# Sorting edges in 8 chunks of columns instead of 26, beside the table products of a graph kernel

## Chip, cores and metric

The kernel runs on one core of a Trainium2 chip. The metric is device time of one execution in microseconds (us), lower is better.

## What is computed

The reference is a two-layer graph network on 3125 nodes with 512 features and 53125 directed edges: graph attention, two linear attentions, two mixtures of experts, and an equivariant message layer. The change touches only the start of layer 0. There the edges are needed in the order of their destination tile (25 tiles of 128 nodes), and every node needs its query, key and value row:

```
K = (x @ Wk + bk).reshape(-1, H, DK)
Q = (x @ Wq + bq).reshape(-1, H, DK)
V = (x @ Wv + bv).reshape(-1, H, DV)
att = jnp.einsum('mhd,mhd->mh', Q[receivers], K[senders]) / np.sqrt(DK)
...
agg = jax.ops.segment_sum(msg, receivers, num_segments=N)
```

## The kernel before

Each stage is a block in which the five engines run their own programs and meet through semaphores; a stage ends when all of its engines are through. The stage in question is `front0`. It does three things.

**Tables.** For each of 25 node tiles n (NT = 25), VectorE normalizes the tile (`norms(n + 1)`, one tile ahead), TensorE transposes it (lines 574, 580), ScalarE copies the transposes out (L537, L545), TensorE makes three products of 12 matmuls together (L610, w = 0, 1, 2 for queries, keys and values), VectorE adds a bias into `rows[:, w]` (L482), and SyncE stores the row block of 256 KB to DRAM (L378). Line 375 stores the transposed tile too, so SyncE issues four stores a tile. There is one buffer `rows[:, w]` for each w: before L482 of tile n may write it, VectorE waits until the store of tile n - 1 has landed (`need(vec, s_store[w], 16 * n)`).

**The sort.** Each edge gets a slot in a table ordered by destination tile. VectorE works the slots out; its steps are woven between the rows of the tables by `order(k)`, with k = 3n + w, which runs just ahead of the L482 of that k. There are 416 columns of 128 edges (ET = 416), taken in chunks of `SORT_W = ET // SORT_C` columns: `place(c)` at k = 19 + 2c (two operations on a tile of 25 x SORT_W, L276 and L279), the second half, here called placed(c), at k = 20 + 2c (a reduction over the 25 groups, L286, and five small operations, L288 to L295). GpSimd then sends one indirect DMA for each column (L423, the scatter): 128 pairs of 8 bytes go to computed rows of the DRAM table `slots`. Ahead of the first column of a chunk it waits for placed(c) of that chunk. Each scatter also waits for the landing of the one 16 before it (SORT_AHEAD = 16, one semaphore for each of the 16).

When all chunks are placed, `reached()` (L300, L303) runs, TensorE adds up its result (`reached_counts`, L591), and `owners` (L307) reads that sum.

**The mixer.** After all 25 tiles, the weights are loaded anew and a loop of 25 tiles follows (`mix`, L629, L638, L647). The stage ends after it, and after the read of the finished slot table (L407, L525).

Of the kernel before, what the change touches and what calls it, by code (L numbers as in the profile page):

```python
# [18 lines left out]
NT = -(-N // P)  # L19
# [24 lines left out]
SN = ST // SB  # L44
SQ = SB // 4
SS = SB // 2
SORT_C = 26
SORT_W = ET // SORT_C
PLACE_STEPS = 8
SORT_AHEAD = 16  # L50
RANKED = 2 + U + NT
BASED = RANKED + 7
PLACED = BASED + PLACE_STEPS * SORT_C
LEAD_STEPS = 5
# [4 lines left out]
def need(eng, sem, value):  # L59

    if isinstance(value, int) and value <= 0:
        return
    eng.wait_ge(sem, value)


def last_tile(n):
    return isinstance(n, int) and n == NT - 1
# [244 lines left out]
def front0(nc, io, keep):  # L312
# [5 lines left out]
    with Stage(nc, "f0") as s:  # L318
# [35 lines left out]
        with nc.Block() as block:  # L354
# [73 lines left out]
            def _(vec):  # L428
# [15 lines left out]
                def order(k):  # L444

                    if k < 2:
                        member(3 + k)
                    elif k < 15:
                        rank(2 * (k - 2))
                        if k < 14:  # L450
                            rank(2 * (k - 2) + 1)
                    elif k == 15:
                        totals()
                    elif k == 18:
                        bases(pcnt[:, 0:NT], pcnt[:, NT:2 * NT])
                    elif 19 <= k < 19 + 2 * SORT_C:
                        if k % 2 == 1:
                            place((k - 19) // 2)
                        else:
                            placed((k - 19) // 2)  # L460
                    elif k == 19 + 2 * SORT_C:
                        reached()
                    elif k == 22 + 2 * SORT_C:
                        owners(pcnt[0:1, 2 * NT:2 * NT + ST])

                norms(0)
# [6 lines left out]
                def tables(i):  # L473
                    for j in range(U):
                        n = U * i + j
                        if 0 < n < NT - 1:
                            norms(n + 1)
                        for w in range(3):
                            order(3 * n + w)
                            vec.wait_ge(s_mm, 3 * n + w + 1)  # L480
                            need(vec, s_store[w], 16 * n)
                            vec.tensor_tensor(rows[:, w, :], acc[w][:], bias[:, w, :], ALU.add).then_inc(s_rows, 1)  # L482
# [82 lines left out]
            def _(pe):  # L565
# [3 lines left out]
                def transposes(n):  # L569
                    pe.wait_ge(s_xn, n + 1)  # L570
                    need(pe, s_xT, n)
                    for c in range(KC):
                        cols = slice(P * c, P * (c + 1))
                        ins = pe.transpose(tpn[:, cols], xn[:, cols], keep.ident[:])
                    ins.then_inc(s_tp, 1)
                    pe.wait_ge(s_xh, n + 1)
                    need(pe, s_xhT, n)
                    for c in range(KC):
                        cols = slice(P * c, P * (c + 1))
                        ins = pe.transpose(tph[:, cols], xh[:, cols], keep.ident[:])  # L580
                    ins.then_inc(s_tp, 1)

                def group_counts():
                    pe.wait_ge(s_up, 32)
                    pe.wait_ge(s_k, RANKED + 1)
                    pe.matmul(pcnt[:, 0:NT], upper[:], sort.total[:], start=True, stop=True)
                    pe.matmul(pcnt[:, NT:2 * NT], ones[:], sort.total[:], start=True, stop=True).then_inc(s_cnt0, 1)

                def reached_counts():
                    pe.wait_ge(s_k, PLACED + 2)  # L590
                    pe.matmul(pcnt[0:1, 2 * NT:2 * NT + ST], ones[0:NT, 0:1], sort.reached[:], start=True, stop=True).then_inc(s_cnt0, 1)  # L591
# [3 lines left out]
                def tables(i):  # L595
                    for j in range(U):
                        n = U * i + j
                        if not last_tile(n):
                            transposes(n + 1)
                        if isinstance(n, int) and n == 6:  # L600
                            group_counts()
                        if n == NT - 1:
                            reached_counts()
                        pe.wait_ge(s_xT, n + 1)
                        for w in range(3):
                            need(pe, s_rows, 3 * (n - 1) + w + 1)
                            if isinstance(n, int) and n == 0:
                                pe.wait_ge(s_w[w], 16)
                            for c in range(KC):
                                ins = pe.matmul(acc[w][:], xnT[:, (0, 1, 0, 1, 2)[j], P * c:P * (c + 1)], W[:, c, D * w:D * (w + 1)],  # L610
                                                start=c == 0, stop=c == KC - 1)
                            ins.then_inc(s_mm, 1)
                tables(0)
                tables(1)
                tables(2)
                with pe.Fori(3, NB - 1) as i:
                    tables(i)
# [2266 lines left out]
```

## Time and profile before

| | us |
|---|---|
| median of three runs | 5439.59 |
| lowest and highest | 5439.23, 5454.58 |
| the profiled execution, its own time | 5439.23 |
| span of its trace | 5437.4 |
| VectorE's wait at L482 from 130 us on, "remote" | 406.9 |
| busy time of the 416 scatters on GpSimd | 404.3 |

The span is the time from the first to the last instruction that the profiler saw. A wait is idle time of an engine with the name of what ended it; "remote" means that it ended with no event of this core's engines beside it, as a landing DMA does when its record is missing. "Issue" is time in which an engine waited for nothing that the profile shows.

### The profile page before, as it was taken

To read this page: it belongs to the slowest core of one execution; us is meant where nothing else is said; L and a number is where in the kernel's file an instruction comes from. 1 tells how busy PE (TensorE), PEld (TensorE's weight loads), DVE (VectorE), ACT (ScalarE), POOL (GpSimd) and SP (SyncE) were. 2 spreads that over 40 slices of the span, in tenths; PEclk is the share of its full clock that TensorE was granted. 3 is DMA by queue.
4 is the path that set the end of the run, shared out by engine and by line. 5 is a ranking of instruction groups with operands and counts; after the bars stand their busy time and mean duration, and the time that the engine had idled before them with its cause. 6 is when DMAs were issued, how large, how long until landed. Compare 5 with 4: busy or idle time off the path is not lost. (4 is left out here: it accounts for less than half of the span.)

```text
span 5437.4 us, 61186 instructions
## 1 busy us (share of the span) xinstructions
PE 4448.5 (82%) x16601; PEld 2321.8 (43%) x16601; DVE 3747.4 (69%) x9502; ACT 2087.3 (38%) x4527; POOL 3070.9 (56%) x2739
## 2 busy tenths in 40 slices
PE   6424379887886888889596869999999999999977
PEld 3212146422222444445464634444444455554543
DVE  6212222487888888877486558888888888888874
ACT  1000012222222333311232646666666666666630
POOL 0766720266665666640033158888888888888810
PEclk9767689888887999999798989999999999999988
DMA  4101031366665666630565678889899898888854
GB/s 147 32 28 36 28 116 46 93 181 181 181 185 145 176 180 180 178 97 24 211 193 181 230 230 205 210 209 214 207 210 214 206 209 207 207 208 203 207 145 142
DMA packets 361842, 881.30 MB, mean 162 GB/s; under 512 B 67295, under 2 KB 119502, under 8 KB 361257
## 3 DMA queue, kind: packets, MB, share of 16 engines
q0 software_dynamic: 216464, 662.10, 48.8%
q1 hardware_dynamic: 132639, 188.67, 10.6%
q10 hardware_dynamic: 12426, 26.88, 1.3%
q8 instruction: 132, 2.16, 0.2%
q14 instruction: 181, 1.48, 0.1%
HBM read 663.42 MB, written 214.45 MB: 161 GB/s over the span
## 5 line engine op out<-in xcount | busy, mean ns | idle before, releaser
L2007 POOL DMA_INDIRECT mid_acc<-m_out,m_il x416 | 747.6, 1797 | 146.9 <-issue 114.9
L723 POOL DMA_INDIRECT s_krow<-mid_att_rows,s_ix x440 | 416.2, 946 | 528.1 <-ACT s_ix L759 307.8
L947 PE MATMUL m_pm<-m_vrow,m_same 128*128 128x512 f32 x880 | 523.4, 682 | 124.9 <-DVE m_vrow L890 83.9
L1997 POOL DMA_INDIRECT m_drow<-mid_drow,m_ig x416 | 464.6, 1117 | 249.9 <-issue 116.7
L423 POOL DMA_INDIRECT mid_slots<-sort_rec,f_row x416 | 404.3, 972 | 295.0 <-DVE f_row L295 163.5
L797 PE MATMUL s_pq<-queries_q,s_same 128*128 x880 | 486.5, 688 | 100.3 <-DVE s_krow L737 52.1
L874 POOL DMA_INDIRECT m_vrow<-mid_att_rows,m_ix x440 | 417.8, 950 | 237.0 <-PE m_pm L948 124.5
L2397 PE MATMUL m_pm<-m_msg,m_same 128*128 128x512 f32 x832 | 472.6, 650 | 56.9 <-DVE m_msg L2091 20.9
L1997 POOL DMA_INDIRECT m_srow<-mid_srow,m_ig x416 | 440.5, 1059 | 126.8 <-issue 122.8
L2389 PE MATMUL m_pws<-m_w,m_hid 32*128 32x512 f32 x832 | 465.4, 639 | 21.9 <-DVE m_hid L2054 13.3
L2390 PE MATMUL m_pwf<-m_w,m_hid 32*128 32x512 f32 x832 | 468.0, 642 | 0.0
L2281 PEld LDWEIGHTS m_pip<-keep_ident,m_drow 128*128 128x128 f32 x2496 | 356.3, 198 | 233.3 <-issue 224.1
L2196 ACT ACTIVATE m_xd<-m_srow,m_sh 128x128 f32<-128x128 f32 x1248 | 404.0, 387 | 0.0
L482 DVE TENSOR_TENSOR f_rows<-f_acc,f_bias 128x512 f32<-128x512 f32 x75 | 51.7, 690 | 490.7 <-remote 406.9
L2281 PE MATMUL m_pip<-keep_ident,m_drow 128*128 128x128 f32 x2496 | 359.7, 282 | 31.4 <-DVE m_drow L2047 26.4
L737 DVE TENSOR_TENSOR s_krow<-s_pq,s_krow 128x512 f32<-128x512 f32 x440 | 300.0, 682 | 117.9 <-PE s_pq L797 53.8
L2089 DVE SCALAR_TENSOR_TENSOR m_msg<-m_x0w,m_sh,m_msg 128x128 f32<-128x128 f32 x1248 | 360.5, 341 | 0.0
L895 DVE TENSOR_TENSOR sums_acc<-sums_acc,m_pm 128x520 f32 x440 | 303.4, 690 | 79.6 <-PE m_pm L948 68.6
L2047 DVE TENSOR_TENSOR m_drow<-m_drow,m_srow 128x384 f32<-128x384 f32 x416 | 229.3, 551 | 181.7 <-DMA m_srow<-mid_srow,m_ig 177.2
L2194 ACT ACTIVATE m_xs<-m_srow,m_sh 128x512 f32<-128x512 f32 x416 | 297.6, 715 | 129.9 <-DVE m_msg L2091 108.2
L890 DVE TENSOR_TENSOR m_vrow<-m_vrow,keep_att 128x512 f32<-128x512 f32 x440 | 303.9, 691 | 21.8 <-issue 21.7
L797 PEld LDWEIGHTS s_pq<-queries_q,s_same 128*128 128x128 f32 x880 | 169.3, 212 | 345.8 <-issue 343.2
(384 smaller groups left out, 8951.6 us busy)
## 6 DMA issues: line engine op xcount, KB each, us to landing
mid_att_rows<-f_rows SPq DMA_DIRECT2D x75, 256.0 KB
mid_ys<-e_y SPq DMA_DIRECT2D x57, 256.0 KB
e_line<-in_src_lines POOLq DMA_DIRECT2D x52, 256.0 KB
m_line<-in_src_lines SPq DMA_DIRECT2D x104, 128.0 KB
m_xT<-mid_xhT SPq DMA_DIRECT2D x100, 128.0 KB
g_a<-mid_acc SPq DMA_DIRECT2D x50, 256.0 KB, 3.5
keep_w<-in_w SPq DMA_DIRECT2D x16, 512.0 KB
s_krow<-mid_att_rows,s_ix POOLq DMA_INDIRECT x440
```

Of the source, the lines that this page charges most:

```text
L423: pool.indirect_dma_start(io["slots"], bass.IndirectOffsetOnAxis(ap=sort.row[:, e:e + 1], axis=0), sort.rec[:, e, :], None,).then_inc(s_pu ...
L723: pool.indirect_dma_start(krow[:, k % SS, :], None, io["att_rows"][1], bass.IndirectOffsetOnAxis(ap=ix[:, k:k + 1], axis=0),).then_inc(s_g ...
L797: pe.matmul(pq[k % 5][:], same[:, j, P * a:P * (a + 1)], keep.Q[:, node[k], :], start=True, stop=True).then_inc(s_mm, 1)
L874: pool.indirect_dma_start(vrow[:, k % SS, :], None, io["att_rows"][2], bass.IndirectOffsetOnAxis(ap=ix[:, k:k + 1], axis=0),).then_inc(s_g ...
L947: pe.matmul(pm[k % 4][:, 0:D], mine, vrow[:, k % SS, :], start=True, stop=True)
L1997: pool.indirect_dma_start(row, None, table, bass.IndirectOffsetOnAxis(ap=ig[:, n, t:t + 1], axis=0),).then_inc(s_g[t % S], 16)
L2007: pool.indirect_dma_start(io["acc1"][k % NACC], bass.IndirectOffsetOnAxis(ap=il[:, t:t + 1], axis=0), out[:, k % R, :], None, compute_op=A ...
L2196: ins = act.activation(xd[:, par, P * c:P * (c + 1)], srow[:, (EU * b + k) % S, P * (4 + c):P * (5 + c)], ACT.Copy, scale=sh[:, t, 1 + c:2 ...
L2281: ins = pe.matmul(pip[:, P * (k % B):P * (k % B + 1)], drow[:, k % SD, P * c:P * (c + 1)], keep.ident[:], start=c == 0, stop=c == 2)
L2389: pe.matmul(pws[k % 2][:], hid[0:HID, par, cols], w_2[0:HID, :], start=True, stop=True)
L2390: pe.matmul(pwf[k % 2][:], hid[HID:2 * HID, par, cols], w_2[HID:2 * HID, :], start=True, stop=True).then_inc(s_wm, 1)
L2397: pe.matmul(pm[:], same[:, k // B % 2, k % B, :], msg[:, k % 2, :], start=True, stop=True).then_inc(s_seg, 1)
```

## The change

SORT_C goes from 26 to 8, so a chunk has 52 columns instead of 16 and there are 8 of them. The last chunk is placed at k = 34 instead of 70, and `reached()` runs at k = 35 instead of 71. The sum on TensorE moves from tile 24 to tile 13, and `owners`, which was at k = 74 (22 + 52), goes to k = 39 (23 + 16). The number of scatters stays at 416.

```
-SORT_C = 26
+SORT_C = 8
 SORT_W = ET // SORT_C
...
-                    elif k == 22 + 2 * SORT_C:
+                    elif k == 23 + 2 * SORT_C:
                         owners(pcnt[0:1, 2 * NT:2 * NT + ST])
...
-                        if n == NT - 1:
+                        if isinstance(n, int) and n == 13:
                             reached_counts()
```

## Rows read from the trace of the kernel before

**Rows 1.** The page: busy time of each engine over the whole span.

```profile
PE 4448.5 (82%) x16601; PEld 2321.8 (43%) x16601; DVE 3747.4 (69%) x9502; ACT 2087.3 (38%) x4527; POOL 3070.9 (56%) x2739
```

**Rows 2.** Windows of the stage: stretch, length, busy time by engine, clock, DMA share, GB/s.

```profile
130.25:730.82 600.57, 236.02 (x571) 110.91 (x570) 132.42 (x310) 35.49 (x85) 404.32 (x416) 0.70 0.11 33
...
740.00:1031.00 291.00, 286.33 (x1400) 190.09 (x1400) 84.29 (x135) 64.08 (x101) 0.00 (x0) 0.99 0.20 67
```

**Rows 3.** Waits from 130 to 731 us: total, times, longest.

```profile
DVE f_rows L482 <- remote: 406.9, 25, 38.6
...
POOL mid_slots L423 <- DVE f_row L295: 163.5, 7, 98.7
```

**Rows 4.** Timeline of VectorE, L482, tiles 13 to 15: start, length, idle before.

```profile
353.46 0.69 DVE L482 TENSOR_TENSOR f_rows<-f_acc,f_bias 128x512 f32<-128x512 f32 x1 [1.65 <-issue]
...
372.60 0.69 DVE L482 TENSOR_TENSOR f_rows<-f_acc,f_bias 128x512 f32<-128x512 f32 x1 [14.95 <-remote]
...
393.60 0.69 DVE L482 TENSOR_TENSOR f_rows<-f_acc,f_bias 128x512 f32<-128x512 f32 x1 [19.22 <-remote]
...
416.00 0.69 DVE L482 TENSOR_TENSOR f_rows<-f_acc,f_bias 128x512 f32<-128x512 f32 x1 [19.87 <-remote]
...
429.43 0.69 DVE L482 TENSOR_TENSOR f_rows<-f_acc,f_bias 128x512 f32<-128x512 f32 x1 [10.06 <-remote]
...
431.69 0.68 DVE L482 TENSOR_TENSOR f_rows<-f_acc,f_bias 128x512 f32<-128x512 f32 x1
```

**Rows 5.** Timeline of GpSimd: scatters 144, 207 and 208 (counted from 0).

```profile
339.29 0.95 POOL L423 DMA_INDIRECT mid_slots<-sort_rec,f_row  x1 [8.25 <-DVE f_row L295]
...
419.89 0.96 POOL L423 DMA_INDIRECT mid_slots<-sort_rec,f_row  x1 [0.30 <-issue]
...
432.05 0.96 POOL L423 DMA_INDIRECT mid_slots<-sort_rec,f_row  x1 [11.20 <-DVE f_row L295]
```

**Rows 6.** Windows around a store that SyncE issues at 373.5 us; columns as in rows 2.

```profile
372.00:375.00 3.00, 0.00 (x0) 0.00 (x0) 1.75 (x3) 0.00 (x0) 2.39 (x3) 0.50 0.24 86
375.00:393.00 18.00, 0.00 (x0) 0.00 (x0) 0.00 (x0) 0.00 (x0) 13.62 (x15) 0.50 0.02 1
```

**Rows 7.** Timeline of TensorE and ScalarE: tile 15's transposes and the copy after them.

```profile
418.11 1.06 PE L580 MATMUL f_tph<-keep_ident,f_xh 128*128 128x128 f32 x4
...
427.28 0.60 ACT L537 ACTIVATE f_xnT<-f_tpn 128x512 f32<-128x512 f32 x1 [67.12 <-remote]
```

**Rows 8.** Timeline of VectorE, L482: further steps while scatters stream.

```profile
158.49 0.69 DVE L482 TENSOR_TENSOR f_rows<-f_acc,f_bias 128x512 f32<-128x512 f32 x1 [10.94 <-remote]
...
295.73 0.69 DVE L482 TENSOR_TENSOR f_rows<-f_acc,f_bias 128x512 f32<-128x512 f32 x1 [8.89 <-remote]
...
306.92 0.69 DVE L482 TENSOR_TENSOR f_rows<-f_acc,f_bias 128x512 f32<-128x512 f32 x1 [9.40 <-remote]
...
488.94 0.69 DVE L482 TENSOR_TENSOR f_rows<-f_acc,f_bias 128x512 f32<-128x512 f32 x1 [35.05 <-remote]
511.34 0.69 DVE L482 TENSOR_TENSOR f_rows<-f_acc,f_bias 128x512 f32<-128x512 f32 x1 [20.07 <-remote]
```

**Rows 9.** Timeline of VectorE, L482: w = 0 of tiles 3 and 4, and the last row.

```profile
72.30 0.69 DVE L482 TENSOR_TENSOR f_rows<-f_acc,f_bias 128x512 f32<-128x512 f32 x1 [1.74 <-PE f_acc L610]
...
85.02 0.69 DVE L482 TENSOR_TENSOR f_rows<-f_acc,f_bias 128x512 f32<-128x512 f32 x1 [1.74 <-PE f_acc L610]
...
727.14 0.69 DVE L482 TENSOR_TENSOR f_rows<-f_acc,f_bias 128x512 f32<-128x512 f32 x1 [2.23 <-PE f_acc L610]
```

**Rows 10.** Groups of VectorE from 130 to 731 us: busy, mean ns, idle before.

```profile
L286 DVE TENSOR_REDUCE sort_pos<-sort_work 128x16 f32<-128x400 f32 x25 | 20.4, 818 | 0.0
...
L276 DVE TENSOR_TENSOR sort_work<-sort_rank,f_base 128x400 f32<-128x400 f16 x25 | 14.1, 565 | 0.0
```

**Rows 11.** Timeline of GpSimd: the first and the last scatter.

```profile
130.25 1.01 POOL L423 DMA_INDIRECT mid_slots<-sort_rec,f_row  x1 [98.72 <-DVE f_row L295]
...
729.85 0.96 POOL L423 DMA_INDIRECT mid_slots<-sort_rec,f_row  x1 [0.30 <-issue]
```

## Prediction

> **What bounds the kernel now.** I read the page first. TensorE is busiest over the span, with 82% [rows 1], but that is a mean over many stages, so the second view is the windows of the one stage that the change touches. From the first scatter to the last, 600.6 us, TensorE is busy 236 us and VectorE 132, at a granted clock of 0.70; in the mixer after it TensorE is busy 286 of 291 us [rows 2]. So up to 731 us the stage is bound by a wait, and after that by TensorE. Whatever ends the tables later moves the mixer and everything behind it by the same amount.
>
> The third view, the waits, names that wait: VectorE idles 406.9 us at L482 in 25 waits, ended by "remote". GpSimd waits for a chunk to be placed 163.5 us in 7 waits, of which 98.7 is the one ahead of the first scatter [rows 3]. L482 can wait for two things: its product, or the landing of the store of the same w one tile earlier. TensorE is mostly idle, so it is the landing.
>
> The fourth view is the timeline of VectorE beside that of GpSimd. While scatters follow one another without a gap, the rows of L482 come at 353.46, 372.60, 393.60 and 416.00, so 19.1, 21.0 and 22.4 us apart. Then they come at 429.43 and 431.69, the latter with no wait at all [rows 4]. What happened between is on GpSimd: the scatter at 419.89 was the last of the 16 columns of its chunk, the next chunk was not placed, and GpSimd paused 11.20 us [rows 5]. So 9.5 us after the last scatter began (419.89 to 429.43), everything that was held landed together. It is not bandwidth: the store issued at 373.5 moves at once (86 GB/s over 3 us are its 256 KB) and the DMA engines are then 2% busy for 18 us [rows 6]; yet the row that needs its landing comes at 429.43. ScalarE sees such a delay too: TensorE's transposes end at 419.2 and the copy that waits for them starts at 427.28 [rows 7]. I don't know the mechanism in full; I forecast from its pattern: **unbroken scatters hold the rows, pauses between chunks release them.**
>
> The Trainium skill ("DMA: Bandwidth & Descriptors", Queues, rings and completion order, HWDGE ordering) has a rule that fits: a transfer's semaphore increment is a strongly ordered write, landing only after every earlier write of that DMA engine, across its queues. By that rule the 8-byte writes of the scatters hold back SyncE's stores' signals, as the trace shows with 56 us from issue to use.
>
> Other stretches of unbroken scatters show the same. Rows come at 488.94, after a wait of 35.05, and at 511.34, after 20.07; the first held row of all is k = 24, at 158.49 [rows 8]. The long wait stands at the first row of a tile, ahead of which a tile has a fourth store (L375). With no scatters, a tile takes 12.72 us (72.30 to 85.02) or 4.24 us a row; the last row is at 727.14 [rows 9].
>
> **The change part by part.**
>
> *Fewer, longer chunks on VectorE.* The two operations of place take 565 ns each on 400 elements, the reduction 818 ns [rows 10]. On 1300 elements they are bounded below by the same times and above by 3.25 times them; L482 takes 690 ns for 512 elements, which gives some 1.1 ns an element and about 1.6 us for each of the two. I take 1.0 us more for each and 1.6 us more for the reduction. VectorE's work in all falls (8 chunks, not 26), but VectorE is busy 132 of 600 us, so that is worth nothing. On the path stands only the first chunk, ahead of the first scatter at 130.25 [rows 11]: +2 us, as part of it hides in VectorE's waits for TensorE there (bounds 0 and 4).
>
> *GpSimd no longer pauses.* 63 scatters took 339.29 to 419.89, 1.279 us each [rows 5]. 416 of them from 132.3 end at 664.4, instead of 731. placed(c) now runs just ahead of row 20 + 2c, so right after row 19 + 2c; at c = 3 that is row 25, needed at 132.3 + 156 x 1.279 = 332 us, and at c = 7 row 33, needed at 598. Row 25 comes near 180 (below), row 33 near 404. So every chunk is ready and no pause is left. GpSimd gains 66 us, and nothing waits for that: the slot table is read after the mixer.
>
> *What is late next: the rows.* With no pause they keep their held pace from row 24, at 158.5, to 664.4 - 1.3 + 9.5 = 672.6 us, so for 514 us. The price of a row is the unknown. From [rows 4] and [rows 8] two rows of a tile come 21 to 22.4 us after the one before, say 21.9, and the first row of a tile some 38 (a wait of 35.05, up to 38.6 in [rows 3], and the work around it): 82 us a tile, 27.3 a row. Then 18 rows pass, up to row 42, and 32 are left. After a release three come close together (4 us), the other 29 at 4.24: 672.6 + 4 + 123 = 800. Before it was 727.1. **+73 us.**
>
> The ends: at 11.2 us a row, the shortest held step (295.73 to 306.92, after two short pauses [rows 8]), 45 rows pass, 5 are left and the end is 685, a gain of 42. At 38.6 a row, 13 pass, 37 are left, and the end is 821, +94. At 19.1, the shortest unpaused step of [rows 4], 26 pass: 766, +39. Three of my rows lie at 21 to 22.4 and the first rows of tiles far above, so I stay at 27.3, and the likeliest's own range is +39 to +94.
>
> *The sum on TensorE and owners.* reached_counts leaves tile 24, where row 74's products waited behind it, and falls into the held stretch at tile 13, where TensorE idles. owners waits for it at k = 39; that wait runs beside the landing that row 39 waits for anyway. If this cover is gone, it costs at most a late wake-up as ScalarE's, 8 us [rows 7]. The gain of a matmul ahead of tile 24 is already in the 4.24 a row. I take zero for both (bounds -5 and +8).
>
> **The sum.** The profiled execution took 5439.23 us, 1.8 more than its span, and stands at the median of the runs, 5439.59. 5439.2 + 73 = **5512 us**. No other stage changes.
>
> **Rivals.**
>
> *Break-even on the held pace* (faster or same). The forecast turns on the step. The end stays at 727 when 35 rows pass in 514 us: 14.6 us a row. Between 13.2 and 16.4 the kernel is within 16 us (0.3%, what a measurement can tell) of before; below 13.2 it is faster, down to -42 (5397). For: steps of 11.2 exist. Against: those two followed pauses of GpSimd, the unpaused ones are 19 and up.
>
> *The rows are not held by the stream* (faster). If the landings were slow for another reason, say the sort's own steps between the rows, fewer steps free them: the rows end near 143 + 18 x 12.72 = 372, the mixer's 291 us (and 13 of loading) run beside the scatters until 676, and the end comes 355 us earlier: 5085. The Trainium skill, same page and section, under Arbitration, says that a DMA engine goes round robin between its queues by packet, so a stream of scatters should not starve the stores; the data of the store at 373.5 bears that out, its signal doesn't. Against: rows pass freely just when GpSimd pauses, with the sort's steps still between them [rows 4, 5].
>
> *A long stream gets worse* (slower). No stream before had over 64 scatters; if what holds the signals piles up, the wait on the landing 16 scatters back binds and the period grows. 10% more is 53 us of stream, in which two rows pass: +73 + 53 - 8 = +118, 5557. Against: in 64 scatters the gap stays 0.30 us [rows 5].
>
> **How the numbers follow.** Forecast (+39 to +94, a little beyond included): 0.66. A longer stream: 0.10. Step near break-even: 0.08. Step below 13.2: 0.08. Rows free: 0.08. So slower 0.76, same 0.08, faster 0.16. The likeliest's own range is 5478 to 5533. The range of 8 in 10 goes down past break-even to 5425 and up to 5560: 0.66 + 0.08 + half of the 0.10 + a fourth of the 0.08.
>
> **What would show it.** Right: the last scatter near 663, GpSimd with no wait for L295 after the first; L482's "remote" wait well over 406.9 us; rows 24 to 42 at 20 to 40 us steps; the last row near 800, and the mixer's 291 us unchanged behind it. L276 and L286 eight times each with 128x1300, about 1.6 and 2.4 us. Wrong: rows at 4 us steps while scatters stream, or GpSimd waiting for L295 still, which would mean that rows passed more slowly than one in 33 us.

## The result and the profile after

The changed kernel took 5536.39 us (median of 4 runs, 5530.07 to 5558.39), the kernel before 5447.09 (4 runs, 5439.23 to 5466.08). The ratio is 1.0166, 95% interval 1.0133 to 1.0199: **slower by 1.7%**, some 90 us, where 72 to 73 were forecast (5512, against a kernel before of 5439.59). The profiled execution has a span of 5516.6 us, 79.2 more than before.

First the page and the windows of the stage after, to be held against [rows 1, 2]. The first window goes from the first scatter to the last.

```profile
PE 4443.1 (81%) x16601; PEld 2318.9 (42%) x16601; DVE 3730.2 (68%) x9358; ACT 2085.2 (38%) x4527; POOL 3103.1 (56%) x2739
```

```profile
132.80:691.60 558.80, 145.44 (x360) 68.77 (x361) 88.31 (x129) 22.87 (x55) 430.50 (x416) 0.63 0.08 22
...
820.00:1100.00 280.00, 276.53 (x1360) 182.28 (x1358) 82.51 (x130) 61.70 (x98) 0.00 (x0) 1.00 0.17 55
```

The scatters now need 559 us instead of 600, and TensorE does only 360 matmuls beside them instead of 571. The mixer is the same block of work as before, only later: from the last row to the slot table it takes 303.8 us, before it took 303.5. The waits from 130 to 731 us, against [rows 3]:

```profile
DVE f_rows L482 <- remote: 441.8, 18, 42.5
...
POOL mid_slots L423 <- DVE f_row L295: 101.4, 1, 101.4
```

GpSimd waits for a chunk once, ahead of the first scatter. VectorE waits longer in fewer waits. Its timeline, against [rows 4, 8], is the more regular one:

```profile
203.24 0.69 DVE L482 TENSOR_TENSOR f_rows<-f_acc,f_bias 128x512 f32<-128x512 f32 x1 [1.13 <-PE f_acc L610]
210.94 0.69 DVE L482 TENSOR_TENSOR f_rows<-f_acc,f_bias 128x512 f32<-128x512 f32 x1 [5.37 <-remote]
219.38 0.69 DVE L482 TENSOR_TENSOR f_rows<-f_acc,f_bias 128x512 f32<-128x512 f32 x1 [7.75 <-remote]
235.47 0.69 DVE L482 TENSOR_TENSOR f_rows<-f_acc,f_bias 128x512 f32<-128x512 f32 x1 [15.39 <-remote]
264.87 0.60 DVE L307 TENSOR_SCALAR keep_owner<-f_pcnt 1x440 int32<-1x440 f32 x1 [26.95 <-remote]
285.87 0.69 DVE L482 TENSOR_TENSOR f_rows<-f_acc,f_bias 128x512 f32<-128x512 f32 x1 [20.40 <-remote]
...
487.47 0.69 DVE L482 TENSOR_TENSOR f_rows<-f_acc,f_bias 128x512 f32<-128x512 f32 x1 [21.71 <-remote]
509.87 0.69 DVE L482 TENSOR_TENSOR f_rows<-f_acc,f_bias 128x512 f32<-128x512 f32 x1 [21.71 <-remote]
...
554.67 0.69 DVE L482 TENSOR_TENSOR f_rows<-f_acc,f_bias 128x512 f32<-128x512 f32 x1 [42.53 <-remote]
...
689.07 0.69 DVE L482 TENSOR_TENSOR f_rows<-f_acc,f_bias 128x512 f32<-128x512 f32 x1 [21.71 <-remote]
719.19 1.89 DVE L482 TENSOR_TENSOR f_rows<-f_acc,f_bias 128x512 f32<-128x512 f32 x3 [27.85 <-remote]
...
796.92 0.69 DVE L482 TENSOR_TENSOR f_rows<-f_acc,f_bias 128x512 f32<-128x512 f32 x1 [2.74 <-PE f_acc L610]
```

Rows run freely to 203 us and then ever slower. From 285.87 on they come in steps of exactly 22.40 us, with 44.80 ahead of the first row of a tile (509.87 to 554.67): 89.6 us a tile. The stream ends at 692 us, three rows follow together at 719, and from there a tile takes 12.7 us. The last row is at 796.92, against 727.14 [rows 9]: +69.8. Nothing of it is given back: the last step of the stage comes 70.2 us later (1100.75 against 1030.60). The other 9 us of the span lie behind this stage, where no instruction was changed.

The scatters, against [rows 5, 11]:

```profile
132.76 1.10 POOL L423 DMA_INDIRECT mid_slots<-sort_rec,f_row  x1 [101.44 <-DVE f_row L295]
134.17 2.21 POOL L423 DMA_INDIRECT mid_slots<-sort_rec,f_row  x1 [0.30 <-issue]
...
690.74 1.80 POOL L423 DMA_INDIRECT mid_slots<-sort_rec,f_row  x1 [0.30 <-issue]
```

Their pace has three stretches, as these windows show (columns as in [rows 2]; the last pair of busy time and count is GpSimd's):

```profile
132.70:203.30 70.60, 60.73 (x160) 28.17 (x160) 63.27 (x89) 10.32 (x25) 55.91 (x49) 0.95 0.22 75
203.30:447.00 243.70, 56.67 (x130) 26.13 (x130) 14.30 (x23) 8.35 (x20) 185.22 (x193) 0.61 0.06 16
447.00:691.60 244.60, 28.04 (x70) 14.48 (x71) 10.84 (x18) 4.21 (x10) 189.40 (x176) 0.56 0.05 13
```

One scatter each 1.47 us up to 203 us, beside the sort's steps of VectorE; each 1.26 up to 447; each 1.40 in the mean from there on, where some take 0.96 us, some 1.10 and one in about 16 some 1.8. Before, they came each 1.29 us from the start (22 up to the first held row).

And the sort's steps on VectorE, against [rows 10]:

```profile
L286 DVE TENSOR_REDUCE sort_pos<-sort_work 128x52 f32<-128x1300 f32 x8 | 22.0, 2756 | 0.0
...
L276 DVE TENSOR_TENSOR sort_work<-sort_rank,f_base 128x1300 f32<-128x1300 f16 x8 | 12.0, 1503 | 0.0
```

### The profile page after: what moved, and what is told of

Read it like the earlier page. It is cut to its first block and busy times, and to the rows that moved or that the text cites. A ratio compares the mean times of both kernels' runs of the same rounds, so it can differ in the third digit from the quotient of the medians.

```text
span 5516.6 us, 61024 instructions
## 1 busy us (share of the span) xinstructions
PE 4443.1 (81%) x16601; PEld 2318.9 (42%) x16601; DVE 3730.2 (68%) x9358; ACT 2085.2 (38%) x4527; POOL 3103.1 (56%) x2739
## 3 DMA queue, kind: packets, MB, share of 16 engines
q14 instruction: 180, 1.47, 0.1%
## 5 line engine op out<-in xcount | busy, mean ns | idle before, releaser
L423 POOL DMA_INDIRECT mid_slots<-sort_rec,f_row x416 | 431.5, 1037 | 229.7 <-issue 128.3
L482 DVE TENSOR_TENSOR f_rows<-f_acc,f_bias 128x512 f32<-128x512 f32 x75 | 51.5, 690 | 553.6 <-remote 441.8
L574 PE MATMUL f_tpn<-keep_ident,f_xn 128*128 128x128 f32 x100 | 20.1, 335 | 448.8 <-issue 405.9
```

The costliest lines, as they stand in the source:

```text
L423: pool.indirect_dma_start(io["slots"], bass.IndirectOffsetOnAxis(ap=sort.row[:, e:e + 1], axis=0), sort.rec[:, e, :], None,).then_inc(s_pu ...
```

## The experiments

Three theories were on the table from the first runs on: A, the stream of scatters holds the landings of SyncE's stores (the prediction's reading); B, it makes each unmet wait of VectorE long, whoever signals; C, the moved sum and owners cost the time. D came out of e4: while scatters stream, TensorE gets through one instruction each 1.40 us. e1 to e8 are single executions, e9 to e12 are timed with three to five rounds.

The runs were made on several chips, and the kernel before took from 5450 to 5482 us beside them, so the table gives places in the trace as well: times within the stage compare from chip to chip. "Slot copy" is the copy of the finished slot table (L525), the last step of VectorE in the stage. All are us.

| run | time, before beside it | first, last scatter | mean period | last row | slot copy |
|---|---|---|---|---|---|
| before | 5447, - | 130.3, 729.9 | 1.445 | 727.1 | 1030.6 |
| changed | 5536, 5447 | 132.8, 690.7 | 1.344 | 796.9 | 1100.8 |
| e1 late owners | 5552, 5474 | 132.3, 690.8 | 1.346 | 797.6 | 1101.3 |
| e2 landing every 16 | 5535, 5474 | 132.7, 710.6 | 1.393 | 775.7 | 1079.0 |
| e3 two in flight | 5531, 5474 | 134.5, 696.9 | 1.355 | 774.8 | 1077.9 |
| e4 scatters after tables | 5638, 5474 | 366.7, 922.3 | 1.339 | 365.1 | 1185.4 |
| e5 half products | 5482, 5479 | 115.7, 674.9 | 1.347 | 721.1 | 1025.0 |
| e6 landing every 4 | 5357, 5479 | 132.5, 887.8 | 1.820 | 367.3 | 893.3 |
| e7 landing every 8 | 5233, 5479 | 134.4, 779.0 | 1.553 | 369.7 | 784.5 |
| e8 one in flight | 5654, 5479 | 132.4, 1182.0 | 2.529 | 363.7 | 1187.4 |
| e9 as e7, 26 chunks | 5210, 5450 | 130.4, 776.7 | 1.557 | 359.9 | 782.3 |
| e10 landing every 12 | 5247, 5450 | 133.6, 742.7 | 1.468 | 372.0 | 798.9 |
| e11 as e7, none at the end | 5189, 5450 | 132.7, 765.0 | 1.524 | 367.8 | 770.4 |
| e12 as e11, 26 chunks | 5213, 5482 | 132.4, 758.2 | 1.508 | 361.1 | 763.7 |

### e1: the sum and owners back at the end

```
-                    elif k == 23 + 2 * SORT_C:
+                    elif k == 3 * NT - 1:
                         owners(pcnt[0:1, 2 * NT:2 * NT + ST])
...
-                        if isinstance(n, int) and n == 13:
+                        if n == NT - 1:
                             reached_counts()
```

> The chunks stay at 8; the sum on TensorE goes back to tile 24 and owners to k = 74, as before the change. Theory A (an unbroken stream of scatters holds the landing of SyncE's stores, and nothing else): only one wait less in the stream, the rows still come every 22.4 us, the last row within 5 us of 797, the time within 10 us of the changed kernel's. Theory B (while scatters stream, every wait of VectorE that is not met at once costs some 22 us, whoever signals, the sum on TensorE included): the 26.9 us wait at L307 is gone and the rows behind it come one step, 22 us, earlier, so one more row passes in the stream; the last row again only some 4 us earlier. Theory C (the moved sum and owners are what costs): the last row near 727, a gain of 70 us.

The last row is at 797.6 and the slot copy 0.5 us from the changed kernel's, so theory C falls: the move of the two steps costs nothing at the end of the stage. The rows around the place where L307 had waited:

```profile
242.99 0.69 DVE L482 TENSOR_TENSOR f_rows<-f_acc,f_bias 128x512 f32<-128x512 f32 x1 [19.64 <-remote]
287.85 0.69 DVE L482 TENSOR_TENSOR f_rows<-f_acc,f_bias 128x512 f32<-128x512 f32 x1 [42.59 <-remote]
```

Without L307 the first row of tile 13 still comes two steps (44.9 us) after the row before it; in the changed kernel it was 50.4 us (235.47 to 285.87). Theory B had forecast that a whole step, 22 us, would go with that wait, and only 5.5 went. Theory A has a flaw as well: in the changed kernel L307 waited 26.95 us for TensorE, with no DMA in it.

### e2 and e3: short breaks in the stream, fewer scatters in flight

e2:

```
-                    need(pool, s_put[e % SORT_AHEAD], 16 * (e // SORT_AHEAD))
+                    for h in range(SORT_AHEAD if e % SORT_AHEAD == 0 else 0):
+                        need(pool, s_put[h], 16 * (e // SORT_AHEAD))
```

> 8 chunks, but ahead of every 16th scatter GpSimd waits until all scatters so far have landed, which took 1.9 us from the issue in the trace. The stream is broken every 16 scatters, as the chunks of before broke it, but for some 2 us only. Theory A: 2 us pauses let the held stores land each time; rows come nearly free, the last one near 420 us, and the mixer runs beside the rest of the scatters: the stage ends 250 to 300 us earlier, 5200 to 5280 us. Theory B: a wait of VectorE ends at the first pause, so one to three rows pass every 21 us; the last row near 600 and the time near 5350. If a pause has to last 9 us to release anything, as the pauses of before did: no change to the changed kernel's 5518 but 26 x 2 us more of stream, 5550.

e3:

```
-SORT_AHEAD = 16
+SORT_AHEAD = 2
```

> 8 chunks, and a scatter waits for the landing of the one 2 before it instead of 16. A landing comes 1.9 us after the issue, so the period is some 1.3 to 1.6 us where it was 1.26 to 1.40. Theory A and B both: if it is the number of scatters in flight that holds the rows, rows pass at 4.24 us each and the kernel gains over 250 us (5200 or less); if it is the rate at which scatters are issued, the rows stay at 22.4 us a step and the time is 5518 plus up to 100 us of longer stream with few rows in it.

Both only put the held pace off. In e2 rows are free to 216 us, come 3 to 21 us apart up to 338, and in steps of 22.4 from 380 on; in e3 they are free to 247 us and in steps of 22.4 from 277 on. One row of each:

```profile
425.23 0.69 DVE L483 TENSOR_TENSOR f_rows<-f_acc,f_bias 128x512 f32<-128x512 f32 x1 [21.72 <-remote]
```

```profile
478.54 0.69 DVE L482 TENSOR_TENSOR f_rows<-f_acc,f_bias 128x512 f32<-128x512 f32 x1 [21.74 <-remote]
```

In e3 no more than two scatters are in flight and the steps are the same. What holds the rows is not a heap of outstanding scatters, and a complete landing every 16 of them doesn't clear it. Theories A and B both forecast a gain of 165 us or more for e2; the slot copy came 22 us earlier. Only the last line of that expectation, a pause too short to release anything, was near. For e3 the second case of its expectation came: the rows stay at 22.4 us.

### e4: the scatters after the tables

```
                 pool.wait_ge(s_empty, 16)
+                pool.wait_ge(s_rows, 3 * NT)
```

> 8 chunks, but GpSimd starts its 416 scatters only when all 75 rows are out, so none runs beside the tables. If the scatters are what holds the rows: tiles take 12.7 us throughout and the last row comes near 375 us. The mixer then runs beside the scatters. If they hold it too (three to four blocked waits of VectorE a tile, 22.4 us each), a mixer tile takes 70 to 90 us instead of 11.6 until the stream ends at 375 + 532 to 580 us, some 6 to 8 tiles pass, and the mixer ends near 1140 to 1160: 5560 us. If the mixer isn't held it ends near 700, the slot table sets the end near 960, and the time is some 5370 us. If the sort's steps were the cause and not the scatters: the last row stays over 700 us.

Alone, the tables take 12.7 us a tile to their end at 365.1, with all of the sort's steps between the rows: the scatters are the cause of the held rows. The mixer beside the scatters is held even worse than I had expected (157 us a tile, not 70 to 90), and it shows by what. Here are two of its tiles on VectorE:

```profile
706.26 0.69 DVE L491 TENSOR_TENSOR f_y<-f_acc,f_bq 128x512 f32<-128x512 f32 x1 [110.33 <-remote]
728.53 0.69 DVE L495 TENSOR_TENSOR f_y<-f_acc,f_bkv 128x512 f32<-128x512 f32 x1 [21.57 <-issue]
750.98 0.69 DVE L499 TENSOR_TENSOR f_v<-f_acc,f_bkv 128x512 f32<-128x512 f32 x1 [21.77 <-remote]
...
863.20 0.69 DVE L491 TENSOR_TENSOR f_y<-f_acc,f_bq 128x512 f32<-128x512 f32 x1 [110.33 <-remote]
```

L495 and L499 wait for a product of TensorE and for no DMA, and each costs 22.4 us. So **theory A, that the landing of the stores is what is late, falls.** The timeline of TensorE has the reason, here some matmuls that follow one another with nothing to wait for, two of 128 columns and two of 512; below them is the window of one mixer tile:

```profile
721.51 0.37 PE L630 MATMUL f_acc<-f_xin,f_w 128*128 128x128 f32 x1 [2.43 <-issue]
724.31 0.37 PE L630 MATMUL f_acc<-f_xin,f_w 128*128 128x128 f32 x1 [2.43 <-issue]
...
780.42 1.01 PE L639 MATMUL f_acc<-f_w,f_xin 128*128 128x512 f32 x1 [1.79 <-issue]
783.22 1.01 PE L639 MATMUL f_acc<-f_w,f_xin 128*128 128x512 f32 x1 [1.79 <-issue]
```

```profile
706.26:863.20 156.94, 28.68 (x56) 14.69 (x56) 3.27 (x5) 2.52 (x4) 120.45 (x112) 0.51 0.03 4
```

One matmul each 2.80 us, and each has a weight load of its own: one instruction each 1.40 us. The granted clock is low there (0.51, about the level of 1.2 GHz), but the length of the matmul isn't what sets the step, as 128 and 512 columns come at the same pace.

Now every step can be counted. The instructions are those of the trace, which has two for each product or sum of the source (24 for the 12 matmuls of a tile's tables) and one for each transpose. A mixer tile has 56 matmuls (32 of L630, 8 of L648, 16 of L639) and 56 loads: 112 x 1.40 = 156.8, and 706.26 to 863.20 is 156.94. A row of the tables has 8 matmuls and 8 loads: 16 x 1.40 = 22.4. The transposes of a tile have 8 and 8, so 22.4 more ahead of its first row, and 64 x 1.40 = 89.6 for a tile. What I had taken for the fourth store was the transposes. The sum at L591 has 2 and 2, which are 5.6 us, and 36 x 1.40 = 50.4 is the step of the changed kernel around L307.

The window of the mixer tile has 112 scatters beside its 112 instructions, so it could as well be one instruction for each scatter. The changed kernel tells the two apart:

```profile
285.87:330.67 44.80, 0.00 (x0) 0.00 (x0) 1.38 (x2) 0.00 (x0) 34.13 (x36) 0.50 0.05 13
...
465.07:599.47 134.40, 13.57 (x32) 6.65 (x32) 5.00 (x8) 2.10 (x5) 103.98 (x96) 0.55 0.05 13
```

In the first window 36 scatters go by in two steps, 32 instructions; in the second 96 in six steps, 96 instructions. The step is 22.40 us in both, so TensorE's pace isn't that of the scatters. It is the scatters that fall to 1.40 us later in the stream.

### e5: half of the matmuls

```
-                            for c in range(KC):
+                            for c in range(2):
...
-                                                start=c == 0, stop=c == KC - 1)
+                                                start=c == 0, stop=c == 1)
```

> 8 chunks, but each of the three table products adds up two of its four 128-deep pieces only: half of the computation of the query, key and value rows is left out. TensorE then has 4 matmuls and 4 weight loads a row in place of 8 and 8, and 8 and 8 for the transposes of a tile as before. Stores, waits and scatters are the same. Theory A (the stream holds the landings of SyncE's stores): the rows come every 22.4 us while scatters stream, the first of a tile after 44.8, 89.6 us a tile, as in the changed kernel. Theory D (while scatters stream, TensorE's instructions complete one each 1.40 us; found in the run with the scatters after the tables, whose mixer tile of 112 instructions took 156.9 us): 8 instructions a row make steps of 11.2 us, 16 + 24 = 40 instructions a tile 56 us. Theory B (each unmet wait of VectorE costs 22 us): 22.4 us a row and up to 89.6 a tile, as now.

```profile
399.51 0.69 DVE L482 TENSOR_TENSOR f_rows<-f_acc,f_bias 128x512 f32<-128x512 f32 x1 [31.12 <-remote]
410.71 0.69 DVE L482 TENSOR_TENSOR f_rows<-f_acc,f_bias 128x512 f32<-128x512 f32 x1 [10.51 <-issue]
421.91 0.69 DVE L482 TENSOR_TENSOR f_rows<-f_acc,f_bias 128x512 f32<-128x512 f32 x1 [10.51 <-remote]
455.51 0.69 DVE L482 TENSOR_TENSOR f_rows<-f_acc,f_bias 128x512 f32<-128x512 f32 x1 [31.08 <-remote]
```

Steps of 11.20 us and 56.00 us a tile, as theory D said; stores, waits and scatters are those of the changed kernel, for which A and B forecast 22.4. **That TensorE gets through one instruction each 1.40 us in the held stretch is shown**, by four counts: 16 instructions (22.4), 8 (11.2), 112 (156.9) and 36 (50.4). Every matmul here has its own load, so the counts don't tell one instruction each 1.40 us from one pair each 2.80.

### e6, e7 and e8: fewer scatters in a given time

e6 and e7 (G is 4 and 8; e10 has 12), and e8 (SORT_AHEAD = 1):

```
-                    need(pool, s_put[e % SORT_AHEAD], 16 * (e // SORT_AHEAD))
+                    for h in range(SORT_AHEAD if e % G == 0 else 0):
+                        need(pool, s_put[h], 16 * len(range(h, e, SORT_AHEAD)))
```

> 8 chunks; ahead of every 4th scatter GpSimd waits until all scatters so far have landed. Period about (4 x 1.27 + 2.1) / 4 = 1.8 us a scatter, so the stream lasts 132 to 880 us. Theory D with a server that has room when scatters come less often: no held rows, 12.7 us a tile, last row near 380, mixer through near 690, end of the stage set by the slot table near 885: about 220 us faster than the changed kernel, 5300. If it is any stream of scatters, however slow, that holds TensorE: 22.4 us a row to 880, end of the stage near 1300 and 5720 us.

> The same with a full landing ahead of every 8th scatter: period about 1.53 us, stream to 770 us. If the held state begins only where scatters come faster than one in some 1.4 us, the rows and the mixer run freely and the stage ends near 780 instead of 1113: 5190 us. If 1.53 us is still too fast: held rows at 22.4 us as with 16, the stage ends near 1120.

> 8 chunks; each scatter waits for the landing of the one before (SORT_AHEAD = 1). Issue to landing was 1.9 us, so a period of 2.2 to 2.6 us and a stream to 1050 to 1210 us. Theory D with a free server: rows and mixer at their free pace (last row near 375, mixer through near 690) and the stage ends with the slot table, 1060 to 1220 us, so 5470 to 5630. If not: rows held, and the end over 1400.

All three came out as theory D with room to spare: the rows are through at 364 to 370 us beside the scatters, and the mixer at 669 (e6) and 666 (e8). The times lie 24 to 57 us above the expected ones (5357 for 5300, 5233 for 5190, 5654 for at most 5630); the kernel before took 5479 beside them, 39 more than where it was first timed. The windows of e7, in the tables and in the mixer, and a pause of GpSimd in it:

```profile
132.00:370.00 238.00, 210.41 (x571) 96.30 (x570) 112.11 (x172) 35.05 (x85) 151.83 (x151) 0.99 0.23 80
400.00:679.00 279.00, 271.35 (x1312) 176.09 (x1310) 79.21 (x123) 59.27 (x96) 179.22 (x183) 1.00 0.16 45
```

```profile
346.60 0.96 POOL L424 DMA_INDIRECT mid_slots<-sort_rec,f_row  x1 [0.30 <-issue]
350.12 0.96 POOL L424 DMA_INDIRECT mid_slots<-sort_rec,f_row  x1 [2.57 <-issue]
```

A pause of 2.57 us after 8 scatters (7 periods of 1.27 and one of 3.5: 1.55 in the mean) is enough for the same 571 matmuls, in 238 us instead of 600, at a granted clock of 0.99 instead of 0.70 [rows 2]. In e8 the scatters become the bound: 1050 us of stream, and the stage ends later than in any other kernel.

### e9 to e12: where the limit is, and what the chunks are worth

e9 is the kernel before with G = 8. e11 and e12 have the pauses of G = 8 up to scatter 344 and 336, and none behind it.

> The kernel before (26 chunks, late sum) with a full landing ahead of every 8th scatter. If chunks matter only through the pauses of GpSimd that they make, and not by VectorE's work: rows free, a chunk is placed every 8.5 us and never waited for, the stage ends near 797 us as with 8 chunks, and the time is within 10 us of that kernel's 5233, 0.955 of before. If the 18 chunks more on VectorE count as such (26 x 2.9 us against 8 x 6): some 25 us longer.

> 8 chunks, a full landing ahead of every 12th scatter, period about 1.44 us. Steps of 8 were free at 1.53 us, of 16 held at 1.37. If the held state is a matter of the mean rate, with the limit near 1.40 us: rows mostly free, stream to 735 us, end of the stage near 750, 45 us better than with 8: 5190. If the limit is nearer to 1.5: the rows fall into steps of 22.4 us at some point, and the stage ends at 1000 to 1110 us, 5440 to 5540.

> 8 chunks, a full landing ahead of every 8th scatter up to number 344, and none after it, when the mixer is over (679 us) and nothing but the slot table is waited for. 64 scatters at 1.27 in place of 1.53 us: the stage ends some 15 us earlier than with the pauses throughout, near 780 us, 5218. No theory has TensorE in it any more by then; if the last products of the mixer are still held, the gain is lost.

> 26 chunks and the late sum as in the kernel before, a full landing ahead of every 8th scatter up to number 336, none after it. Against the same with 8 chunks: the first scatter 2.3 us earlier, rows through 8 us earlier (360 against 368 us), so the mixer is through near 663; the stage ends near 778 us, 0.951 of before, 5183 us. If the chunks mattered by themselves by more than these few us, it would show here as a difference of over 10 us to the run with 8 chunks.

e9 ended its stage 2.2 us ahead of e7: with the held pace gone, 26 chunks and 8 are worth the same. e11's stage ended 14 us ahead of e7's, for some 15 expected. e10 lies on the edge: at 1.468 us a scatter the rows are nearly free (372.0), but the mixer, which has more instructions in a given time, takes 394 us instead of 280 (402.8 to 797.2), and the stage ends 14 us later than with G = 8, not 45 earlier. Two of its four executions took near 5221 us and two near 5271. Its ratio to before is 0.9633 (0.9584 to 0.9683), e9's 0.9545 (0.9518 to 0.9572), e11's 0.9512 (0.9490 to 0.9535) and e12's 0.9502 (0.9475 to 0.9528). The last two don't differ by what was measured; both beat both kernels, that of before by 5% and the changed one, by the quotient of two ratios, by 6.4% (0.951 / 1.0166 = 0.936).

## Why the prediction was right or wrong

*What bounds the stage: half right, and here the mechanism failed.* VectorE's wait at L482 was the right place, and the scatters as its cause are shown by e4. The step "TensorE is mostly idle, so it is the landing" was wrong: what was late was the product, the other thing that L482 waits for. "Remote" said only that no event stood beside the wait's end, and the records of TensorE had ended long before. The same trace had the counter-evidence in [rows 7]: ScalarE waited 8 us for transposes of TensorE, with no DMA in that wait. The rule of the Trainium skill that I cited ("DMA: Bandwidth & Descriptors", Queues, rings and completion order) was put to a delay that has another cause: e5 halves the step with all stores in place.

*VectorE's chunk steps: right.* 1503 ns for an estimate of 1.6 us, 2756 for 2.4, and the first scatter at 132.76 for 132.3.

*GpSimd no longer pauses: right, with a period too short.* One wait is left. But the 416 scatters took 1.344 us each for the 1.279 taken, and the last was at 690.7, not 663. Some 9 us of that lie ahead of 203 us, where scatters of up to 2.25 us stand beside the sort's longer operations. One of these is here, beside the scatter of 2.21 us at 134.17:

```profile
134.01 1.51 DVE L276 TENSOR_TENSOR sort_work<-sort_rank,f_base 128x1300 f32<-128x1300 f16 x1
```

The Trainium skill ("SBUF — State Buffer", SBUF: two separate sides) has a VectorE operation with two inputs in SBUF and a GpSimd one that reads SBUF excluding one another on a shared pair of ports. The scatter of 2.21 us beside that operation of 1.51 us agrees with it, and no run here tests it. Some 20 us more are the period of 1.40 us from 447 us on. In its effect that is a mild form of the rival "a long stream gets worse", but not by its mechanism: the gap ahead of a scatter mostly stays 0.30 us, and it is the scatter that is longer.

*The price of a row: the step that was mis-sized, three times, in ways that cancel.* (1) The rows ran free up to row 35 (203 us), where before row 24 was the first one held (158.5); the full steps begin behind row 38 (235.5). That goes with the pace of the scatters: before, the first held row came 28 us after they had begun at 1.29 us each; in the changed kernel they came each 1.47 us up to 203, and row 38, the first with a wait of over 10 us, came 32 us after that. No run tests this by itself. (2) A held row costs 30.2 us (453.6 us from 235.47 to 689.07 for 15 rows, 5.6 of them for the moved sum), not 27.3: a tile took 89.6 us for the 82 of my sum, and no unbroken stream of before lasts that long (81 us). (3) After the stream's last scatter the next row needs 28.5 us (690.74 to 719.19), not 9.5. ScalarE's two copies of the transposes show the held pace going on in that time:

```profile
699.66 0.60 ACT L537 ACTIVATE f_xnT<-f_tpn 128x512 f32<-128x512 f32 x1 [76.20 <-remote]
710.15 1.51 ACT L545 ACTIVATE f_xhT<-f_tph,f_beta,f_gamma 128x128 f32<-128x128 f32 x4 [9.89 <-remote]
```

The transposes, 16 instructions, are out 21.1 us after row 53 (22.4 at the full step), and then all three products of the tile are there within 9 us. Why the held pace outlives the stream by some 18 us here, and what ends it, is open. By my terms 32 rows were left at 673 us; measured, 21 rows were left at 719. 719.2 + 77.7 = 796.9, and my sum was 800. So +73 for +69.8 is a good number from a wrong split.

*The sum on TensorE and owners: right to call it nothing* (e1: 0.5 us), though the wait itself was 26.95 us and not at most 8. No landing covered it: from row 38 on TensorE had the 16 instructions of the transposes, which the next row waited for anyway, and the sum's 4, together 28.0 us at 1.40 (29.4 measured to L307). The sum's own are 5.6 us. These didn't reach the end of the stage, as row 53 was the last held one with the late sum too (e1) and row 54 came at 719.2 in both.

*The rivals.* Rows free would have needed other evidence than there was: e4 shows that the sort's steps don't hold them. Its remark that the data of the store at 373.5 moved at once [rows 6] pointed away from the stores. Break-even on the pace didn't come: held steps are no mean of 11 to 38 us but multiples of one constant.

*What the sum left out.* The runs differ by some 90 us, and this stage accounts for 70. The profiled executions differ by 9 more behind the stage, where the code is the same. That part, from the slot copy to the end of the span, took 4407 us before and 4416 in the changed kernel, and 4415 to 4465 in the other twelve traces, so 9 us there can't be put down to the change. What the rest is, beside the scatter between executions (5530 to 5558, 5439 to 5466), is open.

*The pauses of before.* In the trace of before, rows came free again within 11 us without scatters and ran free for some 15 to 20 us after the scatters went on. That is what 26 chunks gave the kernel, unasked, and 8 took away; it is read from the trace, as no run puts such pauses back into 8 chunks. A wait written down ahead of every 8th scatter (e7) does better with 2.6 us, and keeps the held pace from coming at all. Whether it is the mean pace that counts or the length of an unbroken run isn't shown: every 16th, at 1.37 us a scatter from 230 us on (e2), was held, and every 8th, at 1.55, was not.

## What to carry to other kernels

When an engine's waits all come out in one constant step, count the instructions that its partner issues in the step before naming a DMA: a step of 22.4 us was 16 instructions of TensorE, and halving those of the products halved it. A small busy share of an engine is no proof that nobody waits for it. Wide chunks ahead of an asynchronous stream take away pauses that may have been doing useful work; if a stream of small indirect DMAs runs beside TensorE, pace it (here a complete landing every 8), and stop pacing when TensorE is through. A forecast from a pattern can come within 3 us of its main term with its mechanism wrong, so test the mechanism also when the number fits.

## What the runs showed of the hardware

- While GpSimd issued indirect DMAs of 128 x 8 bytes to DRAM without breaks (one each 1.26 to 1.40 us), TensorE completed one instruction each 1.40 us, matmul or weight load, of 128 or 512 columns: 22.4 us for 16, 11.2 for 8, 50.4 for 36, 156.9 for 112. The step was the same with 36 scatters beside 32 instructions and with 96 beside 96. The DMA engines were 2% busy meanwhile [rows 6]. What the two share, and whether a stream of other DMAs does the same, isn't settled by these runs.
- The held pace comes in gradually (waits of 5.4, 7.8 and 15.4 us from 211 us on), after 22 scatters in the kernel before (at 1.29 us each), after some 55 in the changed kernel (the first 48 at 1.47) and after some 76 with two in flight (the first 64 at 1.50). At a mean of 1.55 us a scatter it never came.
- Beside the tables the records of matmuls do not show it: a tile's 32 matmuls stand together within 14 us (511.07 to 524.64), and their products are seen one each 22.4 us. The Trainium skill ("Perfetto Trace Analysis", Summary: the profiler window per engine type) says that a TensorE record ends at an estimate and leaves out the semaphore's way. Here they lie far apart: the 24 matmuls of a tile are all recorded in the 12 us below, a timeline row of TensorE in the changed kernel, and VectorE uses their three products at 554.67, 577.07 and 599.47. In the mixer of e4 the records show the pace itself.

```profile
512.83 11.81 PE L610 MATMUL f_acc<-f_w,f_xnT 128*128 128x512 f32 x24
```
